# Cross-attention and LUT feed-forward, one core: staging and load order of the last context batch, and placement of the layernorm row chains

**Profiler page.** How to read it: one execution, slowest core, us unless ns; L and a number is a source line. 1 busy time by engine, 2 the same in 40 slices (tenths; PEclk the granted TensorE clock), 3 DMA queues, 4 the chain that set the end, 5 groups by cost and what they waited for, 6 DMA issues and landing times.

```text
span 2517.6 us, 35971 instructions
## 1 busy us (share of the span) xinstructions
PE 2470.9 (98%) x13056; PEld 2108.8 (84%) x13056; DVE 1496.7 (59%) x3569; ACT 1137.8 (45%) x2485; POOL 453.3 (18%) x678
## 2 busy tenths in 40 slices
PE   8999998999999999999999999999999999999999
PEld 7888987888888888888888888888888888887887
DVE  8777765456565555556565555555555555555453
ACT  5555444454545454545454444444444444443110
POOL 1000000222222222222222222222222222221211
PEclk9999999999999999999999999999999999999999
DMA  7556556322222222222235412121211211123211
GB/s 250 184 174 192 164 173 238 109 76 84 67 76 72 89 68 83 72 84 68 76 110 194 173 59 71 52 68 59 75 61 58 72 59 59 59 68 132 106 73 51
DMA packets 178319, 255.37 MB, mean 101 GB/s; under 512 B 15584, under 2 KB 114144, under 8 KB 178144
## 3 DMA queue, kind: packets, MB, share of 16 engines
q1 hardware_dynamic: 178144, 253.08, 30.4%
HBM read 181.73 MB, written 71.30 MB: 101 GB/s over the span
## 4 chain that ended last, share of the span: by engine, by line
PE 87%; DVE 5%; ACT 3%; DMA 3%; issue 2%; POOL 1%; SPq 0%; ACTq 0%; DVEq 0%; POOLq 0%
PE bank L773 27%; PE bank L707 27%; PE bank L723 7%; PE bank L807 7%; PE bank L756 7%; PE bank L744 4%; PE bank L645 4%; PE bank L668 3%; DMA w_scratch<-small_split 1%; DVE residual L1350 1%; DMA x_scratch<-raw 1%; PE bank L617 1%; DVE residual L1335 1%; ACT probs L1084 0%; DVE small_split L1304 0%
## 5 line engine op out<-in xcount | busy, mean ns | idle before, releaser
L773 PE MATMUL bank<-weights_split,small_split 128*128 128x512 f32 x3072 | 769.8, 399 | 5.8 <-DVE small_split L1559 5.8
L707 PE MATMUL bank<-acts_split,weights_split 128*128 128x512 f32 (+1 forms) x3264 | 748.9, 379 | 0.0
L773 PEld LDWEIGHTS bank<-weights_split,small_split 128*128 128x128 f32 x3072 | 557.9, 188 | 118.5 <-DVE small_split L1559 6.1
L707 PEld LDWEIGHTS bank<-acts_split,weights_split 128*128 128x128 f32 x3264 | 573.6, 189 | 99.6
L1670 POOL TENSOR_SCALAR probs<-probs,row_numbers 128x256 f32<-128x256 f32 x512 | 240.2, 483 | 1408.2 <-DVE row_numbers L1549 1408.2
L1084 ACT ACTIVATE probs<-probs,row_numbers 128x256 f32<-128x256 f32 x512 | 256.4, 502 | 488.4 <-DVE row_numbers L1544 487.9
L1538 DVE CUSTOM_DVE_ANT_0 probs<-bank,mask_tile 128x256 f32<-128x256 f32 x512 | 197.0, 421 | 216.5 <-PE bank L723 214.9
L1663 POOL TENSOR_TENSOR rope_x<-rope_x,sin_t 128x512 f32<-128x512 f32 (+1 forms) x136 | 167.9, 1234 | 459.1 <-ACT rope_x L1062 458.4
L723 PEld LDWEIGHTS bank<-small_split 128*128 128x128 f32 x1536 | 218.3, 190 | 24.8 <-DVE small_split L1523 4.5
L723 PE MATMUL bank<-small_split 128*128 128x256 f32 x1536 | 225.1, 283 | 4.4 <-DVE small_split L1523 4.0
L1523 DVE TENSOR_TENSOR small_split<-rope_a,small_split 128x512 fp32r<-128x512 f32 (+1 forms) x136 | 89.9, 661 | 217.1 <-ACT small_split L1068 217.1
(11 more groups left out here) (109 smaller groups left out, 2385.3 us busy)
## 6 DMA issues: line engine op xcount, KB each, us to landing
raw<-in_L_xattn_wq SPq DMA_DIRECT2D x61, 512.0 KB, 4.4
raw<-in_L_xattn_wo SPq DMA_DIRECT2D x61, 512.0 KB, 3.5
k_scratch<-small_split SPq DMA_DIRECT2D x64, 256.0 KB, 2.1
v_scratch<-small_split SPq DMA_DIRECT2D x32, 512.0 KB, 2.9
x_scratch<-raw SPq DMA_DIRECT2D x64, 256.0 KB, 2.8
acts_split<-x_scratch SPq DMA_DIRECT2D x32, 512.0 KB, 6.8
small_split<-k_scratch SPq DMA_DIRECT2D x64, 256.0 KB, 2.6
mask_tile<-in_mask_BxSxS_ff SPq DMA_DIRECT2D x64, 256.0 KB, 3.5
```

The costliest lines, as they stand in the source:

```text
L707: last = pe.matmul(query_bank(j)[:, 0:wide], wq_s[:, h, c, a, :], xT[:, c, m, b * S:b * S + wide], start=c == 0 and i == 0, stop=c == C - ...
L773: last = pe.matmul(out_ps[part][:, :], o_s[:, a, u % 2 * S + t * P:u % 2 * S + (t + 1) * P], wo_s[:, h, m, n * BANK:(n + 1) * BANK], start ...
```

**Old kernel.**

| | before |
|---|---|
| median of 3 runs | 2520.37 us (2516.81 to 2521.05) |
| profiled execution, its own time | 2519.43 us |
| its span in the trace | 2517.6 us |
| PE busy | 2470.9 us (98%) |
| DVE busy | 1496.7 us (59%) |
| ACT busy | 1137.8 us (45%) |
| POOL busy | 453.3 us (18%) |
| moved by DMA | 255.37 MB, mean 101 GB/s |
| chain that ended last | PE 87%, DVE 5%, ACT 3%, DMA 3% |

**Computes.**

```python
def attention(query, key, value, mask, wq, wk, wv, wo):
    q = (query @ wq).reshape(bs, sq, HQ, DK).transpose(0, 2, 1, 3)
    k = (key @ wk).reshape(bs, sk, HKV, DK)
    v = (value @ wv).reshape(bs, sk, HKV, DV)
    k = jnp.repeat(k, n_groups, axis=2).transpose(0, 2, 1, 3)
    v = jnp.repeat(v, n_groups, axis=2).transpose(0, 2, 1, 3)
    q, k = apply_rope(q, pos), apply_rope(k, pos)
    scores = jnp.einsum('bhqd,bhkd->bhqk', q, k) / sqrt(DK)
    attn = softmax(scores + mask[:, None])
    out = jnp.einsum('bhqk,bhkd->bhqd', attn, v).transpose(0, 2, 1, 3)
    return out.reshape(bs, sq, HQ * DV) @ wo

x = x + attention(layernorm(x), ctx, ctx, mask, wq, wk, wv, wo)
w = take_along_axis(lut4, idx_from_4_bitplanes(qweight))
x = x + layernorm(x) @ w.T + bias
```

**Modification.** In the last batch the second half (D1) of the previous decoded tile goes through key staging, and both halves are stored before the first two query weights are loaded. The eight loads of turned activations, which were issued together ahead of the key stores, are issued one behind each key store. The loads of the four output weights move up among the stores of V2, D0 and D1, the splits of two of them come before the low half of V3, and the other two follow the first two query ropes instead of the first four attention units. One decode pick moves from ahead of the keys to the first of them, and those behind it shift by a step. In attention the query ropes of units 0 and 1 (`LATE`) start at the head of the next unit. In batches 1 to 6 the K row is transposed behind V0 instead of ahead of it and the V row behind V3 instead of ahead of it, and the steps of their chains on ScalarE, VectorE and SyncE are shifted with them. The work of every engine stays the same in kind and amount.

```diff
+    LATE = (0, 1)
...
-        def staging(i, last=False):
-
-            if i in K_TURNS or last and i == D0:
-                return k_stage_all, k_stored[0]
-            return v_stage_all, v_stored
+        def staging(b, i):
+
+            keys = (V1, V3, D0) if b == NB - 1 else (V1, V3, D1) if b == NB - 2 and i == D1 else (V1, V3)
+            return (k_stage_all, k_stored[0]) if i in keys else (v_stage_all, v_stored)
...
-                if not first:
+                if last:
+                    store_weights(b - 1, D0)
+                    store_weights(b - 1, D1)
+                    for h in range(2):
+                        load_piece(wq[h], acc[:, h, :], wq_in[h])
+                    store_values(V0, 0, 0)
+                    sp.wait_ge(x_tr, 2 * A_ROWS)
+                    load_piece(wq[2], ln_row[:, :], a_raw_in[1])
+                    sp.wait_ge(x_stored, 4 * 16 * A_ROWS)
+                    load_piece(wq[3], raw, raw_in)
+                    store_values(V1, 1, 0)
+                    sp.wait_ge(wide_mm, 1 + b * TS * NN + 2)
+                elif not first:
+                    if b - 1 in V_ROW:
+                        store_row(V_ROW[b - 1], 0)
+                        load_row(K_ROW[b])
                     sp.wait_ge(ctx_lo, 4 * b + 4)
-                    if last:
-                        for h in range(2):
-                            load_piece(wq[h], acc[:, h, :], wq_in[h])
-                        store_weights(b - 1, D0)
-                        store_weights(b - 1, D1)
-                        sp.wait_ge(x_tr, 2 * A_ROWS)
-                        load_piece(wq[2], ln_row[:, :], a_raw_in[1])
-                        sp.wait_ge(x_stored, 4 * 16 * A_ROWS)
-                        load_piece(wq[3], raw, raw_in)
-                        store_values(V0, 0, 0)
-                        store_values(V1, 1, 0)
-                        for c in range(C):
-                            load_turned(0, 0, c)
-                    else:
-                        for t in range(TS):
-                            load_context(b + 1, t)
+                    for t in range(TS):
+                        load_context(b + 1, t)
...
+                    if last:
+                        load_turned(0, 0, g)
+                    elif not first:
+                        if g == 1:
+                            store_weights(b - 1, D0)
+                        if g == 2 and b - 1 in V_ROW:
+                            store_row(V_ROW[b - 1], 1)
+                        if g == 3:
+                            store_weights(b - 1, D1)
 
                 if last:
+                    for h in range(2):
+                        sp.wait_ge(w_lo, A_PIECES + h + 1)
+                        load_piece(wo_v[h], early_raw(h), wq_in[h])
                     store_values(V2, 0, 1)
-                    store_weights(b, D0, True)
-                    store_weights(b, D1, True)
-                    sp.wait_ge(k_stored[0], 16 * (NB * K_SLOT0))
+                    store_weights(b, D0)
+                    store_weights(b, D1)
+                    sp.wait_ge(w_lo, A_PIECES + 3)
+                    load_piece(wo_v[2], early_raw(2), a_raw_in[1])
+                    sp.wait_ge(w_lo, A_PIECES + 4)
+                    load_piece(wo_v[3], early_raw(3), raw_in)
+                    sp.wait_ge(k_stored[0], 16 * (NB * K_SLOT0 + 1))
                     sp.wait_ge(k_stored[1], 16 + 16 * NB * (HKV // 2))
                     sp.wait_ge(wide_mm, A_WIDE)
                     load_keys(0)
                     store_values(V3, 1, 1)
-                    for h in range(REP):
-                        sp.wait_ge(w_lo, A_PIECES + h + 1)
-                        load_piece(wo_v[h], early_raw(h), (wq_in[0], wq_in[1], a_raw_in[1], raw_in)[h])
                     return
...
-                if b in K_ROW:
-                    if b in V_ROW:
-                        load_row(V_ROW[b])
-                    elif b + 1 in K_ROW:
-                        load_row(K_ROW[b + 1])
-                    store_row(K_ROW[b], 0)
                 store_values(V0, 0, 0)
                 sp.wait_ge(dq_step, b * DQ_STEPS + 1)
                 load_planes(b + 1)
                 if b in K_ROW:
+                    store_row(K_ROW[b], 0)
+                if b in V_ROW:
+                    load_row(V_ROW[b])
+                elif b in K_ROW and b + 1 in K_ROW:
+                    load_row(K_ROW[b + 1])
+                store_values(V1, 1, 0)
+                if b in K_ROW:
                     store_row(K_ROW[b], 1)
-                store_values(V1, 1, 0)
                 store_values(V2, 0, 1)
-                if b in V_ROW:
-                    if b + 1 in K_ROW:
-                        load_row(K_ROW[b + 1])
-                    store_row(V_ROW[b], 0)
                 store_values(V3, 1, 1)
...
-                if b in K_ROW:
-                    turn_row(K_ROW[b])
-
                 if last:
                     values(2)
                     turn_weights(b)
                     values(3)
                     return
                 values(0)
+                if b in K_ROW:
+                    turn_row(K_ROW[b])
                 values(1)
                 values(2)
+                values(3)
                 if b in V_ROW:
                     turn_row(V_ROW[b])
-                values(3)
...
+                def last_values_high(i):
+
+                    act.wait_ge(wide_mm, 1 + b * TS * NN + i + 1)
+                    if i == V1:
+                        act.wait_ge(k_stored[0], 16 * (b * K_SLOT0 + 2))
+                    elif i == V3:
+                        act.wait_ge(k_stored[0], 16 * (b * K_SLOT0 + HKV // 2 + 4))
+                    else:
+                        act.wait_ge(v_stored, 16 * (b * len(V_TURNS) + (i == V2)))
+                    act.activation(staging(b, i)[0][:, 0:BANK], wide_ps[i % TS][:, :], ACT.Copy).then_inc(stage_hi, 1)
...
                 def weights_high(tile, i):
                     act.wait_ge(w4_tr, tile * 2 + i - D0 + 1)
-                    act.wait_ge(v_stored, 16 * (tile * len(V_TURNS) + V_TURNS[i] + 1))
-                    act.activation(staging(i)[0][:, 0:BANK], w4_ps[i - D0][:, :], ACT.Copy).then_inc(stage_hi, 1)
+                    if staging(tile, i)[1] is v_stored:
+                        act.wait_ge(v_stored, 16 * (tile * len(V_TURNS) + V_TURNS[i] + 1))
+                    else:
+                        act.wait_ge(k_stored[1], 16 * (b * (HKV // 2) + 1))
+                        act.wait_ge(k_stored[0], 16 * (b * K_SLOT0 + 1))
+                    act.activation(staging(tile, i)[0][:, 0:BANK], w4_ps[i - D0][:, :], ACT.Copy).then_inc(stage_hi, 1)
...
@@ -966,17 +977,19 @@
                     act.wait_ge(w4_tr, 2 * b + i - D0 + 1)
                     if i == D0:
                         act.wait_ge(k_stored[1], 16 * (b * (HKV // 2) + HKV // 2 + 1))
-                        act.wait_ge(k_stored[0], 16 * (b * K_SLOT0 + HKV // 2 + 2))
+                        act.wait_ge(k_stored[0], 16 * (b * K_SLOT0 + HKV // 2 + 3))
                     else:
-                        act.wait_ge(v_stored, 16 * (b * len(V_TURNS) + 3))
-                    act.activation(staging(i, True)[0][:, 0:BANK], w4_ps[i - D0][:, :], ACT.Copy).then_inc(stage_hi, 1)
+                        act.wait_ge(v_stored, 16 * (b * len(V_TURNS) + 2))
+                    act.activation(staging(b, i)[0][:, 0:BANK], w4_ps[i - D0][:, :], ACT.Copy).then_inc(stage_hi, 1)
 
                 if last:
                     weights_high(b - 1, D0)
                     weights_high(b - 1, D1)
                     full_bit0()
-                    values_high(V0)
-                    early_values_high()
+                    last_values_high(V0)
+                    last_values_high(V1)
+                if b - 1 in V_ROW:
+                    x_high(V_ROW[b - 1], 0, x_ps[0])
...
-                    if g == 0 and b - 1 in V_ROW:
+                    if g == 2 and b - 1 in V_ROW:
                         x_high(V_ROW[b - 1], 1, x_ps[1])
                     if b in K_ROW:
-                        if g == 1:
+                        if g == 2:
                             row_mean(K_ROW[b])
-                        if g == 2:
+                        if g == 3:
                             row_center(K_ROW[b])
-                        if g == 3:
+                        if g == 4:
                             row_square_in_psum(K_ROW[b])
-                        if g == 5:
+                        if g == 6:
                             row_root(K_ROW[b])
-                        if g == 6:
+                        if g == 7:
                             row_norm(K_ROW[b])
...
-                    stored = b * (HKV // 2 if g % 2 else K_SLOT0) + g // 2 + 1 + (last and g % 2 == 0)
+                    stored = b * (HKV // 2 if g % 2 else K_SLOT0) + g // 2 + 1 + (2 if last and g % 2 == 0 else 0)
...
-                if b in K_ROW:
```

(115 more changed lines are left out.)

18 lines of the change are left out of this document (removed).

**After the run.** Run time stayed within half a per cent, down by 0.35%.

| | before | after |
|---|---|---|
| median of seven runs | 2521.05 us (2516.81 to 2523.91) | 2512.45 us (2507.12 to 2515.13) |
| ratio | | 0.9965, 95% interval 0.9952 to 0.9978 |
| span of the profiled execution | 2517.6 us | 2512.8 us |

The change made the kernel 8.6 us faster; 2498 us had been forecast, with 2507 us as the upper end. The profiled executions differ by 4.8 us, because the profiled one of after (2514.61 us) lies high among its runs.

The account below looks back on a forecast made before the run. PE was taken as the bound in the busiest parts (98% of the span), so vanished stops shorten the run. Terms: 6.0 + 1.5 + 10.2 + 6.4 + 3 - 4.5 = 22.6 us, from 2520.4 to 2498 us, range 2491 to 2507.

Parts of the forecast that it names:

- the last batch: Last batch before attention: stops of 10.2 us go, 3.4 us of slow matmuls come back, 2 us are given back.
- the row part: Row chains of batches 1 to 6: moving row transposes, stores and loads was to save 9 us in all.
- the opening of attention: Start of attention: its 4.0 us stop loses 3 us, slow matmuls 1.5 us, the late key load costs 2 to 3 us.
- two 5.5 us products later, so all 6.0 us should go: Batches 1 to 3: row transposes move behind the fourth V product, ending PE's three waits for the normalised row, 6.0 us.
- the 4.71 us stop of the last batch: PE's second stop there, put down to a key store behind eight activation loads; one load per store should end it.
- the row store moved away from the weight store: Small rope stops in batches 2, 4 and 5, 1.9 us in all, of which 1.5 us were counted as gain.
- 1.5 us each: Slow matmuls behind the 3.1 us row stop and behind attention's opening stop: 1.5 us estimated to come back at each.
- two large stops: Last batch: PE's stops of 5.50 us (ScalarE waiting on a weight store) and 4.71 us (on a key store) both vanish.
- The waits given back: Last batch: 1 us for the last decoded tile behind the third V product, 1 us for key stores sharing queues with loads.
- the late key load: Opening of attention: first key load queued behind all four output weights, giving back 2 to 3 us.
- the late splits: Opening of attention: output-weight splits ahead of the 4.0 us stop move away, gaining 3 us.

**Why the prediction was wrong.**

It forecast 2498 us, a gain of 22.6; the measured one was 8.6 (2521.05 to 2512.45 us), less than half.

**The main cause.** Two large effects of opposite sign, of which only one had been forecast. The last batch got 11.5 us shorter (60.73 to 49.26 us), and the batches ahead of it 8.1 us longer (their end moved from 355.03 to 363.12 us), because the moved row store and row load stand, with 1 MB of context loads, ahead of the first key store of batches 2 to 4. With the row chains alone put back the kernel took 2504.97 us, ratio 0.9938 to the kernel before; with only the two context loads of those batches moved behind the key stores it took 2502.61 us. With the eight activation loads of the last batch issued together again it took 2519.43 us beside 2520.09 us before, one run each, so that nothing of the gain was left. In the profiled executions the row part was to bring 9 us and cost 8.1, which is nearly the whole miss; the last batch brought 11.5 of 11.6, the opening of attention 1.6 of 2.

**The step that failed: the row transposes move "two 5.5 us products later, so all 6.0 us should go".** It has two faults, and the sum that was built on it a third.

1. The move was read on PE alone. The row's first store and the next row's load moved too, from the tail of a batch to the head of the next, where the key stores turn over two staging slots. In batch 4 the first key store landed 7.3 us after its issue, with DMA moving 241 to 357 GB/s, and PE stopped 3.66 us at the seventh key, where before it had stopped 0.22; in batches 2 and 3 it stopped 2.86 and 3.27 us, where before it had stopped 1.38 us and not at all. The same stops stood in the profiles of all five kernels that had this order: 2.65 to 3.05, 1.84 to 3.27 and 2.38 to 3.75 us in batches 2, 3 and 4. The profile of before had the warning: the prediction itself explained the 4.71 us stop of the last batch by a key store stuck behind loads, and didn't apply it to the batches into which the row part put such a store. It even counted 1.5 us of gain there, for "the row store moved away from the weight store".

2. The chain moved with its end. This is the row of batch 1 after the change, timeline (L352 row load, L856 mean, L609 transposes):

```profile
97.81 0.53 SPq L352 DMA_DIRECT2D ln_row<-in_x  x1
...
102.84 1.06 ACT L856 ACTIVATE ln_row<-ln_row 128x1024 f32<-128x1024 f32 x1 [1.57 <-DMA ln_row<-in_x]
...
110.05 1.09 PE L609 MATMUL bank<-ident,ln_row 128*128 128x128 f32 x8 [1.56 <-ACT ln_row L878]
```

The row is loaded at 97.81 us, behind the V0 store for which SyncE waits, where it had been loaded at 89.89. The transposes, which by the diff move past one V product and not two, came at 110.05 instead of 104.25, and still waited 1.56 us instead of 1.29. Where the context loads did not interfere (they moved behind the key stores), the three row stops were 1.38, 1.63 and 0.80 us, 3.8 in all of the 6.0 that should have gone, and the last batch began only 2.2 us earlier than before, where the row part was to bring 9.

3. The slow matmuls behind a stop were taken as given: "1.5 us each" for the row stop of batch 2 and for attention's opening. In the kernel with the rows put back the same row stop, 2.91 us long, cost nothing behind it (24 matmuls of width 512 in 5.73 us, where the kernel before had 7.28). The new stops of batches 3 and 4 cost 1.6 and 2.3 us of this kind, and behind the stop that opens attention, which stayed, the first 30 matmuls still took 1.4 us too long.

**Right in its two large stops: the last batch.** Forecast were 10.2 us of stops, 3.4 us of slow matmuls behind them and 2 us given back, 11.6 in all; measured 11.5. For both stops the mechanism is shown. D1 in key staging: with the query weight loads put back ahead of both stores, D1's high half still came 0.9 us after the D0 store was issued, with no stop ahead of the third key, and the batch lost 3.1 us, not 5.5 and more (whether storing both halves ahead of these loads would have removed the stop by itself, no run shows). One load behind each key store: with the loads together the batch took 56.85 us and PE stopped 6.43 us. The waits given back were 0.92 us on the decoded tile, as forecast, and 1.23 on the keys, where the size of 1 us was right by luck: it was to come from key stores that share the queues with one load each, but ScalarE's waits on those stores were 0.2 and 0.3 us. The stop came from the V1 store, issued behind 1 MB of query weights, which held the first key's high half 3.79 us.

**Right in sum, wrong in its parts: the opening of attention.** Forecast were 3 us gained with 1.5 us of slow matmuls, and 2.5 us given back to the late key load, together 2; measured 1.6. But the stop on the key load was 6.55 us, and what the late splits had cost (4.0 us) went down to 1.5. The key load's place in the queue was named as the cause. Issued ahead of the last two output weights, it left a stop of 4.46 us and gained nothing in all: the opening took 113.03 us instead of 112.72, as the third output weight then came later. A larger part begins earlier: the V2 store behind 1 MB of output weights held ScalarE 5.85 us, and with that store first the stop fell to 3.38 us and the opening to 109.57 us. These are single executions; the stop varied from 5.00 to 6.55 us in three kernels with the same last batch and opening, so the store is worth 1.6 to 3.2 us of it. That the sum came out near the forecast is luck.

The Trainium skill, in "DMA: Bandwidth & Descriptors", section "Two DMAs through the same engine are not ordered", says that descriptors within one queue of one DMA engine start in the order of issue. All DMA of this kernel is issued by SyncE. The traces are in keeping with it: a key store of 256 KB lands in 2.2 us in the median and in 7.3 us with 2 MB issued up to 2.7 us ahead of it. No run here tells such an order from bandwidth that the transfers share.

**Left open.** The profiled spans differ by 4.8 us and the medians by 8.6. The row part is what varied most: in five kernels with the changed row chains and their context loads in place the last batch began at 358.73, 360.82, 361.84, 363.12 and 363.82 us, though their code up to there is the same. So the 8.1 us that the part cost in the profiled execution lie near the upper end of 3.7 to 8.8. The stops at the seventh keys of batches 2 to 4 and at the row transposes of batches 1 to 3, with the slower matmuls behind them, add up to 11.5, 13.3, 14.0, 15.6 and 17.4 us in the same five, which accounts for most of the spread; why a stop is longer, or followed by slow matmuls, in one run and not in another stays open. The slot wait left in batch 2 where there was no such backlog (1.38 to 1.50 us) was not followed either.

**What to carry to other kernels.**

When work moves, list what each queue and each in-order engine gets at its new place, and not only the instruction whose wait is to go: add up the bytes that are issued ahead of the next small store that somebody waits for, and hold the sum against the time until its staging slot is needed again. Bulk loads that nobody needs soon go behind those stores; here the two context loads were not split until the V products at the end of the batch, and moving them gave as much as putting the whole row part back (2502.61 and 2504.97 us). And a wait names only its last releaser: look at which other input was ready how long before, and at what the fix delays in its turn. Here moving the key load took 2 us off a 6.5 us stop and nothing off the stretch.

**What the runs showed of the hardware.**

The penalty behind a stop of PE is not a function of its length alone. In the changed kernel a stop of 3.66 us was followed by a granted clock of 0.50 (the 1.2 GHz level) in the windows up to 242 us, 3.5 us behind the stop, and by 2.3 us of loss. In the kernel with the key load moved ahead of two output weights, two stops of 2.69 and 2.66 us stood in batches 2 and 3; behind the first the granted clock was 0.50 (132 to 135 us) and the 48 matmuls took 7.39 us, behind the second it stayed at 1.00 and they took 6.02. Window behind the second (us, busy of PE, PEld, DVE, ACT, POOL, granted clock, DMA share, GB/s):

```profile
185.00:188.00 3.00, 3.00 (x27) 3.00 (x27) 3.00 (x8) 1.58 (x5) 0.00 (x0) 1.00 0.58 178
```

Of the stops told here, those of 3.27 us and more were all followed by slower matmuls. Among the shorter ones it went either way: one of 1.88 us was followed by eight transposes in 1.64 us instead of 1.04, one of 3.07 us by 24 matmuls in 7.28 us, and one of 2.91 us in the same place by the same 24 in 5.73.

The Trainium skill, in "TensorE: Matmul & The Clock Gate", section "What's actually happening", describes two states, 1.2 GHz and 2.4 GHz. The windows that lie wholly on one side, at 0.50 and at 1.00, agree.
